# Interleaving the output matmuls of both halves of tiles 0 to 2 between two PSUM banks

**Profile.** The page is one execution under the profiler, slowest core; times in us unless marked ns, Lnnn a source line. Parts: engine busy times, 40 slices in busy tenths (PEclk is TensorE's granted clock), DMA queues, the critical chain, the costliest instruction groups (busy, mean ns, idle before and its releaser), DMA issues.

```text
span 109.2 us, 2986 instructions; the slowest of 8 cores (107.4 to 109.2 us)
## 1 busy us (share of the span) xinstructions
PE 100.0 (92%) x1217; PEld 88.9 (81%) x1217; DVE 65.9 (60%) x189; ACT 50.9 (47%) x95; POOL 37.5 (34%) x71
## 2 busy tenths in 40 slices
PE   4999989849989899897999999999999999999990
PEld 3768647747769788696999999799999989899990
DVE  5667999069647979795523288847127816525211
ACT  4328075980877784728653323385522460142100
POOL 6127398476996747606200004500000450000000
PEclk9999999975999999999999999999999999999999
DMA  2999999303412042343100053441010001100011
GB/s 44 260 260 380 246 213 346 54 3 84 114 36 55 16 107 65 81 112 76 48 6 0 0 123 80 112 126 52 16 41 0 0 0 51 48 3 0 0 48 48
DMA packets 6799, 9.15 MB, mean 84 GB/s; under 512 B 1055, under 2 KB 5024, under 8 KB 6658
## 3 DMA queue, kind: packets, MB, share of 16 engines
q1 hardware_dynamic: 6786, 8.97, 31.2%
HBM read 4.91 MB, written 1.05 MB: 55 GB/s over the span
## 4 chain that ended last, share of the span: by engine, by line
PE 68%; SPq 11%; DVE 10%; issue 4%; ACT 3%; DMA 2%; ACTq 0%
SPq L256 11%; PE fb L852 6%; PE fb L853 6%; PE fb L854 5%; PE fb L879 5%; PE fb L619 5%; PE fb L881 5%; PE fb L880 5%; PE sc L778 4%; PE fb L861 3%; DVE nmr L1067 2%; PE sc L722 2%; DMA qs<-ql 2%; PE fb L691 2%; PE my L814 2%
## 5 line engine op out<-in xcount | busy, mean ns | idle before, releaser
L852 PE MATMUL fb<-x1h,wi 128*128 128x256 f32 x64 | 18.6, 291 | 0.0
L879 PE MATMUL fb<-wo,hh 128*128 128x256 f32 x64 | 18.6, 290 | 0.0
L1147 DVE SCALAR_TENSOR_TENSOR hl<-fb,hh 128x512 fp32r<-128x512 f32 x16 | 10.9, 684 | 12.4 <-ACT hh L557 12.4
L880 PE MATMUL fb<-wo,hh 128*128 128x256 f32 x64 | 17.9, 279 | 0.0
L881 PE MATMUL fb<-wo,hl 128*128 128x256 f32 x64 | 17.9, 279 | 0.0
L853 PE MATMUL fb<-x1l,wi 128*128 128x256 f32 x64 | 17.8, 278 | 0.0
L854 PE MATMUL fb<-x1h,wi 128*128 128x256 f32 x64 | 17.8, 278 | 0.0
L557 ACT ACTIVATE hh<-fb 128x512 fp32r<-128x512 f32 x16 | 9.6, 597 | 17.5 <-PE fb L861 17.5
L852 PEld LDWEIGHTS fb<-x1h,wi 128*128 128x128 f32 x64 | 12.1, 189 | 0.2
L853 PEld LDWEIGHTS fb<-x1l,wi 128*128 128x128 f32 x64 | 12.1, 189 | 0.0
L879 PEld LDWEIGHTS fb<-wo,hh 128*128 128x128 f32 x64 | 12.0, 188 | 0.0
(11 more groups left out here) (160 smaller groups left out, 237.2 us busy)
## 6 DMA issues: line engine op xcount, KB each, us to landing
xt<-x SPq DMA_DIRECT2D x4, 256.0 KB, 7.7
wi_raw<-wiT SPq DMA_DIRECT2D x2, 512.0 KB, 7.5
wo_raw<-woT SPq DMA_DIRECT2D x1, 1024.0 KB, 12.7
qs<-qh SPq DMA_DIRECT2D x16, 64.0 KB, 2.0
y<-x SPq DMA_DIRECT2D x8, 128.0 KB, 1.7
qm<-bT SPq DMA_DIRECT2D x4, 128.0 KB, 2.6
qm<-qh SPq DMA_DIRECT2D x4, 128.0 KB, 3.0
qs<-ql SPq DMA_DIRECT2D x8, 64.0 KB, 2.0
```

Source lines behind the costliest of these rows:

```text
L852: pe.matmul(out, wi[:, 0, k, c], x1h[:, f % 2, k, :], start=k == 0, stop=False)
L879: pe.matmul(o, hh[:, i, c], wo[:, i, 0, :], start=i == 0, stop=False)
L880: pe.matmul(o, hh[:, i, c], wo[:, i, 1, :], start=False, stop=False)
L1147: dve.scalar_tensor_tensor(hl[:, 2 * i:2 * i + 2, :], pairs_of(fb[i]), 0.0, hh[:, 2 * i:2 * i + 2, :].bitcast(F32), ALU.max, ALU.subtract) ...
```

**Old kernel.**

| what | value |
|---|---|
| the profiled execution: its own time | 111.17 us |
| its span, slowest core; range over cores | 109.2 us; 107.4 to 109.2 us |
| TensorE matmuls busy | 100.0 us, 92% of the span |
| VectorE, ScalarE, GpSimd busy | 65.9, 50.9, 37.5 us |
| share of TensorE on the chain that ended last | 68% |
| TensorE's low-rank transposes of tile 1 start | 55.40 us |
| ScalarE's last exponentials of tile 2 end | 57.58 us |
| mean granted clock of the slowest core | 0.983 of full speed |

**Task.**

```python
x = x + tanh(g_xattn) * attention(layernorm(x), ctx, mask)          # 16 x 512 x 256
n = layernorm(x)
top1 = argmax(softmax(n @ gate_W.T + gate_b))                       # 8 experts
inter = relu(n @ wi_W.T + wi_b + (n @ lora_A[top1].T) @ lora_B[top1].T)   # 1024 hidden
x = x + tanh(g_ffn) * (inter @ wo_W.T + wo_b)
```

**Change tried.** TensorE's `output(f, t, part)` is replaced for tiles 0, 1 and 2 by `outputs(f, part)`, which for each hidden slice does both halves, alternating between the banks `fb[0]` and `fb[1]` with every matmul. There are 48 matmuls per tile as before. A place in the program that did a quarter of one half (6 matmuls) does one hidden slice of both (6 matmuls). Both halves' `o_full` are counted up by the last two matmuls of the tile. `turn_lowrank(1)` moves behind the last outputs of tile 0. The programs of the other engines, VectorE's order among them, and the outputs of tile 3 stay as they are.

```diff
+            def outputs(f, part):
+                for i in part:
+                    if f == 0 and i % 2 == 0:
+                        pe.wait_ge(wo_done, 1 + i // 2)
+                    if i % 2 == 0:
+                        hl_done.wait(pe, f, i // 2)
+                    if i == 0:
+                        hl_done.wait(pe, f, 1)
+                    for left, right in ((hh, 0), (hh, 1), (hl, 0)):
+                        for t in range(NT):
+                            last = pe.matmul(fb[t][:, 0:D], left[:, i, t * P:(t + 1) * P], wo[:, i, right, :],
+                                             start=left is hh and right == 0 and i == 0, stop=left is hl and i == FT - 1)
+                            if left is hl and i == FT - 1:
+                                last.then_inc(o_full.sem, 1)
...
             scores(2, 0, 1)
-            output(0, 1, quarter(0))
+            outputs(0, range(4, 5))
             turn_x(3)
-            output(0, 1, quarter(1))
+            outputs(0, range(5, 6))
             scores(2, 2, 3)
+            outputs(0, range(6, 7))
+            outputs(0, range(7, 8))
             turn_lowrank(1)
-            output(0, 1, quarter(2))
-            output(0, 1, quarter(3))
             hidden(1, 0)
...
             scores(3, 2, 3)
-            output(1, 1, quarter(3))
+            outputs(1, range(7, 8))
             turn_lowrank(2)
             hidden(2, 0)
...
             gate(3, 0)
             gate(3, 1)
-            output(2, 1, quarter(1))
-            output(2, 1, quarter(2))
-            output(2, 1, quarter(3))
+            outputs(2, range(5, 6))
+            outputs(2, range(6, 7))
+            outputs(2, range(7, 8))
             turn_lowrank(3)
```

More of the change, by code:

```diff
@@ L936, in _ @@
             scores_for_max(2, 3)
-            output(0, 0, quarter(0))
-            output(0, 0, quarter(1))
+            outputs(0, range(0, 1))
+            outputs(0, range(1, 2))
             gate(1, 0)
@@ L941, in _ @@
             turn_max(2)
-            output(0, 0, quarter(2))
-            output(0, 0, quarter(3))
+            outputs(0, range(2, 3))
+            outputs(0, range(3, 4))
             scores(2, 0, 1)
-            output(0, 1, quarter(0))
+            outputs(0, range(4, 5))
             turn_x(3)
-            output(0, 1, quarter(1))
+            outputs(0, range(5, 6))
             scores(2, 2, 3)
+            outputs(0, range(6, 7))
+            outputs(0, range(7, 8))
             turn_lowrank(1)
-            output(0, 1, quarter(2))
-            output(0, 1, quarter(3))
             hidden(1, 0)
@@ L960, in _ @@
             hidden(1, 3)
-            output(1, 0, quarter(0))
+            outputs(1, range(0, 1))
             scores_for_max(3, 0, 1)
-            output(1, 0, quarter(1))
+            outputs(1, range(1, 2))
             scores_for_max(3, 2, 3)
-            output(1, 0, quarter(2))
+            outputs(1, range(2, 3))
             turn_x1(2)
-            output(1, 0, quarter(3))
+            outputs(1, range(3, 4))
             turn_max(3)
-            output(1, 1, quarter(0))
+            outputs(1, range(4, 5))
             gate(2, 0)
             gate(2, 1)
-            output(1, 1, quarter(1))
+            outputs(1, range(5, 6))
             scores(3, 0, 1)
-            output(1, 1, quarter(2))
+            outputs(1, range(6, 7))
             scores(3, 2, 3)
-            output(1, 1, quarter(3))
+            outputs(1, range(7, 8))
             turn_lowrank(2)
@@ L985, in _ @@
             hidden(2, 3)
-            output(2, 0, quarter(0))
-            output(2, 0, quarter(1))
-            output(2, 0, quarter(2))
+            outputs(2, range(0, 1))
+            outputs(2, range(1, 2))
+            outputs(2, range(2, 3))
             turn_x1(3)
-            output(2, 0, quarter(3))
-            output(2, 1, quarter(0))
+            outputs(2, range(3, 4))
+            outputs(2, range(4, 5))
             gate(3, 0)
             gate(3, 1)
-            output(2, 1, quarter(1))
-            output(2, 1, quarter(2))
-            output(2, 1, quarter(3))
+            outputs(2, range(5, 6))
+            outputs(2, range(6, 7))
+            outputs(2, range(7, 8))
             turn_lowrank(3)
```

**After the run.** The edit cost 11.3% of the run time.

The changed kernel takes 123.16 us (median of 4 runs, 122.54 to 124.66), against 110.77 us for the kernel before in the same session (4 runs, 109.83 to 111.61). The medians differ by 12.4 us; the ratio is 1.113, with a 95% interval of 1.100 to 1.127. Executions more than 1.5% above a kernel's fastest, or with one die slower at a lower clock, are left out of every ratio and interval here, but stand in the medians. The profiled execution took 124.66 us, the longest of the four, so its span is not used for the size of the loss.

The account below looks back on a forecast made before the run. TensorE, nearly gapless from 52 us on and running in order, was taken as the bound. Losses of 3.3 (tile 0), 3.0 (tile 1) and 2.7 us (tile 2) sum to 9.0, taking 110.66 to about 119.7 us, range 118.0 to 122.0.

Parts of the forecast that it names:

- Direction and main cause: TensorE before turn_lowrank(f + 1): slower by 9.0 us, waiting for routing behind VectorE's output(f, 0); chance 0.97 for slower.
- Length of each wait: Last output matmul to the transposes: 0.42 + 2.64 + 0.06 = 3.12 us, where 0.12 us would do.
- Wait for ScalarE's exponentials in tile 0: Tile 0 loses about 0.3 us more, as ScalarE's last exponentials end 2.18 us after the transposes start.
- No gain or cost from alternating banks: TensorE's output matmuls: cost goes by columns, with no visible charge per matmul that another bank could save.
- The way to a time that is not slower: One-bank accumulation hides a cost; alternating brings 144 matmuls from 0.117 to about 0.054 us, giving 110.7 us; within 1%: 0.02.
- might cost some granted clock, which widens the range upward: TensorE's idle stretches might lower its granted clock; no size given, only the range widened upward, to 122.0 us.

**Why the prediction was right in its direction and mechanism, and too low in its size.**

- **Direction and main cause: right.** The forecast was slower by 9.0 us because VectorE does the output of half 0 ahead of the next tile's routing, and half 0 now ends with half 1, so TensorE stands before the low-rank transposes until the routing is done. This is the main cause of the measured 12.4 us: the changed kernel shows three idle stretches of 2.62 us there (before: one of 0.15 us); with routing put ahead of the output on VectorE, the interleaving kept, the kernel took 112.56 us beside 111.48 us before; with the halves computed one after the other as before and only their completion told late (and the transposes of tile 1 put behind it), it took 123.22 us.
- **Length of each wait: nearly right.** Forecast were 3.12 us from the last output matmul to the transposes: 0.42 us until VectorE's output starts, 2.64 us for output and routing, 0.06 us to the transposes. Measured were 2.90 us, of which the last two terms are 2.64 and 0.05 us. The first was 0.20 us, for two reasons. Half 0's own last matmul starts 0.12 us ahead of the last one, which the forecast said but did not count. And from that matmul to the output it takes 0.32 us; the 0.42 us were read at a place where VectorE was just finishing `split_x`, an operation started 0.60 us before the output and listed with 0.69 us.
- **Wait for ScalarE's exponentials in tile 0: right.** 0.3 us was allowed, and 0.24 us showed when the gaps were filled.
- **No gain or cost from alternating banks: right.** Six alternating matmuls take 0.69 us, 0.115 us each, as in one bank. The way to a time that is not slower, a hidden charge on accumulating into one bank, does not exist here.
- **Size: too low, 119.7 us against 123.16, outside the range that ended at 122.0.** The step that failed is the sentence that the idle stretches "might cost some granted clock, which widens the range upward": the term was left out of the sum and its room in the range was 2.3 us, where it cost 3.3 us or more. Behind the gaps the granted clock falls to 0.50 for some microseconds and 256-column matmuls start 0.21 us apart, not 0.12. With the gaps filled by matmuls that nobody reads, so that the wait stays and the clock holds, the kernel took 119.89 us. That is 8.4 us of waiting (119.89 less 111.48, in one session), where 9.0 were forecast; the traced delays add up to 8.3 us (2.78 us at each of three places, less the 0.32 us that tile 2 had waited before, and 0.24 us for the exponentials). The rest of the changed kernel's loss is half-speed work: 3.3 us by the times (123.16 less 119.89), 4.0 us if its 12.4 us, measured in the other session, are set against the 8.4.
- **The sum's closeness to 119.89 us is partly luck.** The waiting was forecast 0.6 us too long, and the kernel before took 0.8 us more in that session than the 110.66 us that the forecast started from.

The profile before held the warning. On its slowest core TensorE idled for 1.90 us at 21.3 us, and the 512-column matmuls behind that idle stretch start 0.43 us apart; on core 2 of the same execution an idle stretch of 2.03 us was followed by the same matmuls 0.24 us apart. Rows of core 5, then of core 2:

```profile
23.20 0.38 PE L778 MATMUL sc<-vv,pT 128*32 128x34 f32 x19 [1.90 <-issue]
...
25.38 0.63 PE L691 MATMUL fb<-km,qh 128*128 128x512 f32 x1
25.81 0.63 PE L695 MATMUL fb<-both,bT 128*128 128x512 f32 x1
```

```profile
23.62 0.38 PE L778 MATMUL sc<-vv,pT 128*32 128x34 f32 x19 [2.03 <-issue]
...
24.96 0.40 PE L691 MATMUL fb<-km,qh 128*128 128x512 f32 x1
25.20 0.40 PE L695 MATMUL fb<-both,bT 128*128 128x512 f32 x1
```

So an idle stretch of about 2 us was followed by half rate on one core and not on another. A change that opens three gaps on every core gives the slowest core of eight many chances of such a dip, and the slowest sets the time. In the profiled execution seven of the eight cores dipped behind all three gaps.

**What to carry to other kernels.**

When two results are produced together, look at what the consumer's fixed program order puts behind the first of them: if other work waits in line there, completing the first result later delays all of it. Before reordering a producer, reorder the consumer; here a swap of two calls on VectorE, at three places, brought the interleaved kernel from 123.16 to 112.56 us. That is still 1.1 us above the kernel before: the interleaving itself gained nothing. And count a TensorE idle stretch of 2 to 3 us as possibly more than itself: matmuls behind it may run at half rate. Three stretches cost 8.4 us by their length and 3.3 to 4.0 us more by the clock, and filling them with matmuls nobody reads gave that second part back.

**What the runs showed of the hardware.**

- **The same gap does not always cost the clock.** All cores of the changed kernel had the same three idle stretches of 2.6 us. Seven cores dipped behind every one of them. Core 4 dipped only behind the second, there with 256-column matmuls 0.21 us apart until 88.25 us, and ended first, at 118.9 us. Core 0, the slowest at 122.6 us, dipped behind all three and once before them, near 26 us (0.57 from 24 to 28 us). With late completion and no alternation, the gaps being 2.74 us, all eight cores of the profiled execution dipped behind the third gap, four behind the first and one behind the second. What decides it is not known from these runs. The clock lines of core 4 and core 5 of the changed kernel:

```profile
PEclk9999999999999999999999999997569999999999
```

```profile
PEclk9999999999999999999859999998699999779999
```

- **A dip can begin after the work has resumed.** Behind the third gap core 0 issued its first matmuls at the full rate, 0.12 us apart, and fell to 0.21 us from 106.46 us on. The gap had ended at 105.82 us:

```profile
106.22 0.28 PE L853 MATMUL fb<-x1l,wi 128*128 128x256 f32 x1
106.33 0.33 PE L854 MATMUL fb<-x1h,wi 128*128 128x256 f32 x1
106.46 0.41 PE L852 MATMUL fb<-x1h,wi 128*128 128x256 f32 x1
106.67 0.41 PE L853 MATMUL fb<-x1l,wi 128*128 128x256 f32 x1
```

- **The clock's price can be read from the cores.** Each core span of the changed kernel's four executions, by the core's mean granted clock:

| mean granted clock | cores | mean span |
|---|---|---|
| 0.985 to 0.986 | 4 | 118.0 us |
| 0.971 to 0.972 | 9 | 118.9 us |
| 0.957 to 0.958 | 16 | 120.6 us |
| 0.944 | 2 | 121.8 us |
| 0.930 | 1 | 122.6 us |

That is about 1.2 us for each step of 0.014 in the clock. With the gaps filled, 6 of the 32 cores stand at 0.983 to 0.986 and have a mean span of 118.0 us, the same as the unfilled kernel at that clock, and the other 26, at 0.996 or above, have 116.8 us. So at equal clock the filling changed nothing that these few cores show.
- **In these runs, matmuls with unread results kept the clock up.** In the gaps of 2.6 us they left all cores at 1.00 from 57 to 108 us. Gaps of 0.43 us, left by the kernel with routing first, cost no clock either: its one core below 0.99 (core 0, 0.985) had its dip between 20 and 32 us, ahead of them.
